# Key bias of the attention scores: 16 columns of the query product, copied and added by transposes, in place of a 256-column product per tile

## The edit

The query product takes the ninth 16 columns too (144 columns). ScalarE, after the squares of t-3 and before the copy to `scoresT`, copies those 16 columns, each repeated 16 times, to `key_bias` (128 x 256), once `qk` of the tile is there. TensorE adds one transpose of `key_bias` to the 8 of each half; it waits for the copy after the first 8. The 256-column product per tile is gone, and the last two transposes no longer accumulate. The copy that turns the input over to the query product waits for the query product of four tiles before in place of the scores.

```diff
+        key_bias = sb("key_bias", [P, H * H])
...
                     if a := tile_at(g, j, 0):
                         t, b = a
+                        act.wait_ge(qk_ready, t + 1)
+                        nc.scalar.copy(key_bias[:, :].rearrange("p (h g) -> p h g", h=H),
+                                       q_bank(b)[:, P:P + H].unsqueeze(2).to_broadcast([P, H, H])).then_inc(bias_ready, 1)
                         act.wait_ge(sT_psum, t + 1)
...
                         if t >= G:
-                            act.wait_ge(s_psum, t - (G - 1))
+                            act.wait_ge(q_psum, t - (G - 1))
...
-                        nc.tensor.matmul(q_bank(b)[:, 0:P], xnT[:, quarter_of(j, -1), :],
-                                         q_proj[:, 0:HD, :].rearrange("p i h -> p (i h)"),
+                        nc.tensor.matmul(q_bank(b)[:, 0:P + H], xnT[:, quarter_of(j, -1), :],
+                                         q_proj[:, :, :].rearrange("p i h -> p (i h)"),
                                          start=True, stop=True).then_inc(q_psum, 1)
...
                             for i in range(HD):
-                                mm = nc.tensor.matmul(part, qk[:, b, i, c * P:(c + 1) * P], ident[:, :],
-                                                      start=(i == 0), stop=(i == HD - 1), is_transpose=True)
+                                nc.tensor.matmul(part, qk[:, b, i, c * P:(c + 1) * P], ident[:, :],
+                                                 start=(i == 0), stop=False, is_transpose=True)
+                            if c == 0:
+                                pe.wait_ge(bias_ready, t + 1)
+                            mm = nc.tensor.matmul(part, key_bias[:, c * P:(c + 1) * P], ident[:, :],
+                                                  start=False, stop=True, is_transpose=True)
                         mm.then_inc(sT_psum, 1)
...
-                    if a := tile_at(g, j, 0):
-                        t, b = a
-                        if first_on(t):
-                            pe.wait_ge(s_shifted, t)
-                        nc.tensor.matmul(bank[3][:, 0:H * H], xnT[:, quarter_of(j, 0), :],
-                                         q_proj[:, HD, :].unsqueeze(2).to_broadcast([P, H, H]), start=True, stop=False)
...
                         pe.wait_ge(sT_ready, t + 1)
+                        if first_on(t):
+                            pe.wait_ge(s_shifted, t)
                         for c in range(2):
                             mm = nc.tensor.matmul(bank[3][:, c * P:(c + 1) * P], scoresT[:, c, :], ident[:, :],
-                                                  start=False, stop=(c == 1), is_transpose=True)
+                                                  start=True, stop=True, is_transpose=True)
```

More of the change, by code:

```diff
@@ L259, in xattn_moe_kernel @@
         xn_ready, xnT_psum, xnT_ready = sem("xn_ready"), sem("xnT_psum"), sem("xnT_ready")
-        q_psum, qk_ready = sem("q_psum"), sem("qk_ready")
+        q_psum, qk_ready, bias_ready = sem("q_psum"), sem("qk_ready"), sem("bias_ready")
         sT_psum, sT_ready = sem("sT_psum"), sem("sT_ready")
```

## What the kernel has to compute

```python
Q_ = layernorm(x).reshape(B, L, H, 8) @ Wq + bq
K_ = ctx.reshape(B, L, H, 8) @ Wk + bk
scores = einsum('blhk,blgk->blhg', Q_, K_) / sqrt(64)
attn = softmax(scores, axis=-1)
x = x + einsum('blhg,blgv->blhv', attn, V_).reshape(B, L, -1) @ Wo + bo
x = x + moe(layernorm(x))          # top 2 of 8 experts
```

## Where the time went without the edit

| what | before |
|---|---|
| time, median of 3 (lowest to highest) | 239.74 us (239.28 to 240.04) |
| the profiled execution: time, span | 240.43 us, 238.7 us |
| TensorE (PE) busy | 222.1 us (93%) |
| VectorE (DVE) busy | 183.4 us (77%) |
| ScalarE (ACT) busy | 130.6 us (55%) |
| GpSimd (POOL) busy | 147.9 us (62%) |
| chain that ended last | PE 59%, DVE 20%, issue 7%, ACT 4%, POOL 4% |

### Profiler output for the unedited kernel

The page is one execution under the profiler, slowest core; times in us unless marked ns, Lnnn a source line. Parts: engine busy times, 40 slices in busy tenths (PEclk is TensorE's granted clock), DMA queues, the critical chain, the costliest instruction groups (busy, mean ns, idle before and its releaser), DMA issues.

```text
span 238.7 us, 6269 instructions
## 1 busy us (share of the span) xinstructions
PE 222.1 (93%) x1855; PEld 212.0 (89%) x1855; DVE 183.4 (77%) x437; ACT 130.6 (55%) x361; POOL 147.9 (62%) x165
## 2 busy tenths in 40 slices
PE   7997999999799979899799999999999999999994
PEld 6895889999698969798699999988999999999994
DVE  2799769988989998999966766777666655666784
ACT  2414455765876687456487865444555545545430
POOL 6967444574469868897876365766555333697130
PEclk9998899999999999999999999999999999999999
DMA  4989999999900000001131032112333300001726
GB/s 116 300 167 398 364 278 371 375 377 380 358 31 25 14 22 33 25 11 45 47 90 51 22 91 75 42 44 62 99 93 90 91 21 23 24 24 27 260 77 193
DMA packets 25954, 31.25 MB, mean 131 GB/s; under 512 B 2572, under 2 KB 17328, under 8 KB 25794
## 3 DMA queue, kind: packets, MB, share of 16 engines
q1 hardware_dynamic: 20380, 24.63, 32.7%
q0 software_dynamic: 2432, 4.77, 6.3%
q10 hardware_dynamic: 3110, 1.47, 2.2%
HBM read 16.26 MB, written 14.85 MB: 130 GB/s over the span
## 4 chain that ended last, share of the span: by engine, by line
PE 59%; DVE 20%; issue 7%; ACT 4%; POOL 4%; DMA 3%; DVEq 2%; POOLq 0%; SPq 0%; ACTq 0%
PE bank L1146 24%; PE bank L1165 11%; PE bank L1018 8%; PE bank L1065 6%; DVE qk L1298 4%; DVE pv L365 3%; PE bank L1073 2%; DMA pv<-expert_out 2%; ACT w_sb L773 2%; PE bank L1027 1%; PE bank L1130 1%; PE bank L996 1%; DMA expert_out<-yo,xs 1%; DVE g_tile L1516 1%; DVEq L1513 1%
## 5 line engine op out<-in xcount | busy, mean ns | idle before, releaser
L689 POOL DMA_INDIRECT expert_out<-yo,xs x36 | 37.9, 1054 | 34.0 <-DVE yo L1534 18.7
L365 POOL TENSOR_TENSOR pv<-probs,ctx_sb 128x1408 f32<-128x1408 f32 x14 | 40.1, 2865 | 22.8 <-DVE probs L1349 22.8
L629 POOL DMA_INDIRECT routed<-rows,pos x32 | 36.3, 1135 | 15.9 <-DMA routed<-rows,pos 6.3
L1146 PE MATMUL bank<-xsT,g_tile 128*128 128x128 f32 x312 | 42.0, 278 | 1.4 <-DVE g_tile L1516 1.3
L1165 PE MATMUL bank<-w_sb,hid 128*128 x312 | 41.5, 276 | 0.1
L1146 PE MATMUL bank<-xsT,v_tile 128*128 128x128 f32 x312 | 41.2, 275 | 0.0
L1146 PEld LDWEIGHTS bank<-xsT,g_tile 128*128 128x128 f32 x312 | 37.9, 192 | 2.9 <-DVE g_tile L1516 2.6
L1516 DVE TENSOR_TENSOR g_tile<-g_sb,g_scale 128x512 f32 x39 | 27.1, 696 | 16.5 <-issue 9.5
L1165 PEld LDWEIGHTS bank<-w_sb,hid 128*128 128x128 f32 x312 | 38.0, 192 | 0.4 <-issue 0.4
L1298 DVE TENSOR_TENSOR qk<-bank,ctx_ig 128x2048 f32<-128x2048 f32 x16 | 36.5, 2284 | 2.0 <-ACT ctx_ig L715 1.8
L1146 PEld LDWEIGHTS bank<-xsT,v_tile 128*128 128x128 f32 x312 | 38.0, 192 | 0.0
(11 more groups left out here) (197 smaller groups left out, 324.5 us busy)
## 6 DMA issues: line engine op xcount, KB each, us to landing
routed<-pad_rows SPq DMA_DIRECT2D x4, 2080.0 KB, 20.3
xs<-routed SPq DMA_DIRECT2D x39, 65.0 KB, 1.9
g_sb<-in_L_ffn_w_dram SPq DMA_DIRECT2D x1, 2048.0 KB, 11.7
g_scale<-in_L_ffn_s_dram SPq DMA_DIRECT2D x1, 2048.0 KB, 16.3
v_sb<-in_L_ffn_wv_dram SPq DMA_DIRECT2D x1, 2048.0 KB, 27.0
pv<-expert_out SPq DMA_DIRECT2D x3, 512.0 KB, 4.9
x_sb<-in_x_dram SPq DMA_DIRECT2D x4, 256.0 KB, 6.0
ctx_sb<-in_ctx_dram SPq DMA_DIRECT2D x4, 256.0 KB, 6.2
```

The source lines that it names most:

```text
L365: return eng.tensor_tensor(pv[:, b, g0:g1, :, :], probs[:, b, :, g0:g1].rearrange("p h g -> p g h").unsqueeze(3).to_broadcast([P, many, H, ...
L629: pool.indirect_dma_start(out=routed[:, :], out_offset=bass.IndirectOffsetOnAxis(ap=pos[:, m % TOP, m // TOP:m // TOP + 1], axis=0), in_=r ...
L689: pool.indirect_dma_start(out=expert_out[:, :], out_offset=bass.IndirectOffsetOnAxis(ap=xs_i[:, t % XB, P:P + 1], axis=0), in_=yo[:, t % X ...
L1146: mm = nc.tensor.matmul(psum[:, n * P:n * P + P], weights[:, c % 2, n * P:n * P + P], xsT[:, c % 2, :], start=True, stop=True)
```

## A guess before measuring

TensorE was taken to set the pace in the attention; nine plain steps (5.0) plus three (3.5), minus 0.5 for the first three tiles and about 0.7 absorbed, gave 7.3 us more: 247.0 us, range 242.5 to 250.5.

## Measured

The kernel now needs 3.8% more time.

The changed kernel takes 249.31 us (median of 10) against 240.09 us before: 9.2 us more, ratio 1.0382 with a 95% interval of 1.0354 to 1.0411. The ratio leaves out one slow execution of the changed kernel, of 252.75 us. The profiled execution took 248.36 us with a span of 246.6 us; before it was 240.43 and 238.7.

What follows compares the result with a forecast made beforehand.

Steps and rivals of the forecast that it cites:

- Issue saving of 0.18 us a tile: TensorE, each attention tile: 256-column product (0.43 us) goes, two transposes (0.22) and 16 columns (0.03) come; 2.9 us in 16 tiles.
- The stall in a plain step: TensorE, mid score sum: bias ready about 48.05, first 8 transposes done 47.36; stalls 0.7 us, step grows by 0.5 net.
- The loop doesn't heal: ScalarE's run before the copy hangs, through VectorE, on TensorE's previous scores, so the loop closes at the longer period.
- Steps at the end of a group: Three steps where ScalarE also normalises two tiles: stall near 1.45 us, 1.0 to 1.3 more each, 3.5 together.
- some nine plain steps at 0.5 to 0.6 (5.0): Attention steps with the plain stall: about nine, each 0.5 to 0.6 us longer, 5.0 us in the sum.
- the first three tiles, minus 0.5: Start of the attention, where ScalarE idles: these three tiles were to take 0.5 us off the sum.
- The absorbed part: Attention: about 0.7 us of the loss absorbed in waits on GpSimd, subtracted from the sum.
- The strongest way to the other side: ScalarE's copy is in time after all, only the 2.9 us saving is left: 236.8 us; chance of faster 0.09.

## Review

### Why the prediction was right, and where its sum was short

The forecast was slower, 247.0 us in a range of 242.5 to 250.5; measured 249.31. The direction and the mechanism held; the sum, 7.3 us more against 9.2 measured, was 2 us short.

- **The main cause: TensorE stops in the middle of the score sum for ScalarE's copy to `key_bias`, which stands at the end of ScalarE's run of exponentials, residual, mean and squares.** The waits for it are 9.4 us in 13 of the 16 steps, the time rose by 9.2 us. With only that copy moved to the front of ScalarE's step the kernel took 239.55 us against 239.93 before. The kernel before, given that copy in its late place and the wider query product, but with nothing that reads the copy, took 240.46: the copy's own work is not the cost.
- **Issue saving of 0.18 us a tile.** Forecast as 0.43 us for the product that goes, less 0.22 for two transposes and 0.03 for 16 columns that come. With the copy moved to the front of ScalarE's step, and so in time, a plain step (one with neither a second norm nor a large share of the scalings of `w1`) takes 5.24 us against 5.43 before: 0.19, as forecast.
- **The stall in a plain step.** Forecast: the copy is ready 0.7 us after TensorE has issued the eighth of the score transposes, and the step is 0.5 us longer. Measured: TensorE goes on 0.68 us after it, and the step takes 5.98 against 5.43 us, 0.55 more.
- **The loop doesn't heal.** Forecast because ScalarE's run hangs, through VectorE, on the scores that TensorE summed before. In the changed kernel the chain of what released what comes back to the same point every 5.98 us. With the copy put ahead of two norms in the three steps at the end of a group, and left late in the others, the kernel took 246.52 us: 2.1 to 2.5 us less at equal clock, for 3 x 0.78 = 2.3 us less waiting.
- **Steps at the end of a group, where ScalarE also normalises two tiles ahead of the copy.** Forecast 1.0 to 1.3 us each, 3.5 together; measured 4.1 together (waits of 1.29, 1.29 and 1.65).
- **The terms that were mis-sized: "some nine plain steps at 0.5 to 0.6 (5.0)" and "the first three tiles, minus 0.5".** Two plain steps (41.05 to 51.92 us before) met the forecast with 1.1 together, but the two ahead of them grew by 2.4, since the exponentials in one of them wait 2.2 us for VectorE and carry the copy with them (a stall of 1.36 us). The four steps in which ScalarE scales six or eight pieces of `w1` grew by 2.9, 0.72 each: the recorded stall at the bias is only 0.26 us in them, but the wait for zT grew as well (1.59 to 2.03 us with eight scalings, none to 0.58 with six). These eight steps so made 6.4 us in place of 5.0. In the first two tiles ScalarE idles, but in the wrong place: the exponentials ahead of the second tile's copy wait 1.5 us for VectorE, the bias transpose waits 1.0 us for the copy, and the two tiles lost 0.3. The third took 1.6 less in the profiles, because of the clock (below).
- **The absorbed part.** Forecast: 0.7 us of the loss falls into waits on GpSimd that were there before. Measured: the two steps in which ScalarE had waited 1.15 and 2.38 us for GpSimd took 1.2 us less together.
- **The rest of the difference** is no work of the kernel: TensorE ran at half clock from about 22 to 26 us in the profiled execution of before and not in that of after, so the profiles differ by 7.9 us, while executions of equal mean clock differ by 9.2. An estimate of the whole from these numbers: 6.4 for the eight steps, 4.1 for the three at the end of a group, 0.3 - 1.6 for the first three tiles with 1.2 given back for the clock (240.18 - 238.98), less 1.2 absorbed, is 9.2 us.
- **The strongest way to the other side** was named as 236.8 us, the full 2.9 us of issue saved with the copy in time. With the copy moved to the front of ScalarE's step it was in time, and the kernel took 239.55 us, the same as before within the interval (0.6 to 0.8 us less at equal clock, from few executions): in the steps where TensorE then waits for zT or scoresT, the product had cost nothing before, so its removal gave nothing. That side was overrated.

### What to carry to other kernels

Before work goes from the engine that sets the pace to one with idle time, find the moment at which the first needs the result, and the place in the second's fixed order where it can be made; 0.35 us of copy a tile, on an engine that is 55% busy, cost 9.2 us in one place of its program and nothing measurable in another. If the instructions ahead of it hang on the waiting engine's own last output, the delay returns in every step. And an instruction that stands ahead of a wait may be a filler, and its duration is then no saving: 2.9 us of issue were saved here with the copy in time, and at most some 0.8 us of them reached the end.

### What the runs showed of the hardware

- **Half clock in some executions and not in others.** In the profiled execution of before TensorE had been idle 1.21 us ahead of 22.17 us, and its granted clock was 0.61 and 0.53 of 2.4 GHz in the next two windows of 2 us, so mostly 1.2 GHz; from 26 us it was 1.00. The 16 transposes there took 25.36 - 22.17 = 3.19 us to issue in place of 1.75. Of the 19 executions of before that ran beside the other variants 15 show a mean clock of 0.992 or 0.993 (239.68 to 240.86 us) and 4 one of 0.999 or 1.0 (238.62 to 239.30 us): about 1.2 us for the stretch, if it is the same stretch in all of them; the profile of before, and that of the kernel before with the unread copy, show it at 22 to 26 us. The changed kernel shows both levels too, and in its profiled execution TensorE stopped for 1.36 and 1.65 us (ahead of 37.73 and 111.59 us) with the granted clock at 1.00 all the while. What decides between the levels was not tested.
- **Full clock over a stretch of mostly transposes.** From 80 to 110 us in the kernel before, where TensorE does mostly transposes (16 for the scores, 16 for the values in a step), the granted clock is 1.00 (first the window: length, busy us and count of PE, granted clock, DMA share, GB/s; then its value transposes):
```profile
80.00:110.00 30.00, 26.26 (x225) 1.00 0.06 21
L1065 PE MATMUL bank<-ident,pv 128*128 128x128 f32 x84 | 10.2, 273 | 0.5 <-ACT x_sb L797 0.5
```
The Trainium skill, "TensorE: Matmul & The Clock Gate", Part 4 on the PE-mode transpose, gives about 275 ns for a 128x128 bf16 transpose inside a kernel, and this trace has 273 ns for its fp32 ones. It also says that the full clock doesn't engage for transposes; here it is granted while transposes with a few products between them run, 16 of them in 1.75 us against 3.19 at half clock, and the measurement decides.
- **A transpose that ends a wait costs more than its place in a row.** After the wait the next one started 0.17 us later (43.71 to 43.88), against 0.11 in a row; over 13 waits that is 0.8 us at most.
